# The first pass of a graph-network kernel: a chunk's small steps and held products in a later place of the queues

## The chip, the cores and the metric

One core of a Trainium2 chip runs the whole kernel. The metric is the device time of one launch in microseconds.

## What is computed

Four layers of a graph network share one adjacency matrix adj (4096 x 4096, float32) and node features x (4096 x 128):

```python
# three rounds of a graph MLP (u starts as x)
for _ in range(3):
    v = mlp(adj @ u, uv_W1, uv_b1, uv_W2, uv_b2, uv_W3, uv_b3)   # leaky_relu, slope 0.01
    u = mlp(adj @ v, vu_W1, vu_b1, vu_W2, vu_b2, vu_W3, vu_b3)
x = layernorm(x + v)
x = layernorm(x + relu(inv_deg * (A' @ x) @ W.T + b))            # A' = a*adj + (1-a)*I
x = layernorm(x + (x @ W_self.T + (adj @ x) @ W_neigh.T + b))
x = layernorm(x + filter2(relu(filter1(x))))                     # filter: adj @ (f * (adj @ (x @ W)))
```

The last round's u is not used, so there are 11 products of adj with a 4096 x 128 matrix (the kernel's stages 0 to 10: uv, vu, uv, vu, uv_norm, conv1, conv2, filter1, relu, filter2, out).

## The kernel before, in words

**Numbers as pairs.** Each row of adj is scaled by a power of two and split in two float16 values, head and tail (value minus head). x is split likewise, chunk by chunk. A product is then three float16 matmuls for each 128 rows of depth (lines 1008 to 1010): head with head, head with tail, tail with head.

**Units.** The 4096 nodes are 8 chunks of 512, a chunk is 4 rows of 128. Row t = 4i + j is row j of chunk i. Each row has 8 blocks q of 512 columns. A block (i, c) of adj is 512 x 512, as 4 pieces.

**First pass (this is where the change is).** For each row t and each block q, in this order of work: SyncE loads the row in four parts (2 MB), three rows ahead. ScalarE sums magnitudes of the next row (`row_magnitudes`, L563), VectorE makes the row's scale (`row_scales`, L718 to 712) and scales three parts (`scale_part`, L729), ScalarE the fourth (L572). TensorE transposes a block (`transpose`, L1019) three blocks ahead of where it multiplies (LEAD = 3, with TURNED = 4 banks). ScalarE writes the head of it (`heads`, L595), VectorE the tail (`tails`, L735), SyncE stores head and tail to adjT in HBM for the later stages (`store_piece`). TensorE multiplies it (`multiply`) into the accumulator acc0 for stage 0. All four engines run a loop over (t, q) and meet by semaphores only; each queue is worked off in the order in which it is written.

**A chunk's end.** When the 32 blocks of chunk i-1 are multiplied, VectorE makes z from acc0 (`z_of_first`, L784), and TensorE may write acc0 again only after that (the wait on s_z ahead of `multiply` at j = 0, q = 0). Then come the small steps of the chunk, in the loops of the next chunk i: TensorE layer1, ScalarE layer1 (L610), TensorE layer2, ScalarE layer2 (L618), TensorE layer3, VectorE bias3 (L812), ScalarE layer3 (L630, the new x of the chunk), VectorE chunk_largest (L884), GpSimd's reduction over partitions (L534), VectorE chunk_scale (L707 to L712), ScalarE x_head (L649), VectorE x_tail (L897). At (3, 2) TensorE broadcasts the rows' scales (L1161), which ScalarE copies (L684). The bank m0 serves the broadcast and the three layers in turn.

**Stage 1 in the first pass.** Stage 1 needs adj times the new x. Where the new x of a chunk c is there, the first pass also does that product for blocks just made. For c up to i-2 TensorE does it block by block, a row at a time ("regions", `region`, at q = c, banks gathered[0] and [1] in turn), and VectorE adds them (`add_regions`, L755 and L758). The blocks (i-1, i-2) and (i-1, i-1) cannot wait in the ring, so they are held in four slots of their own and multiplied whole in the next chunk, as 12 matmuls with 512 columns (`held`, `whole`), and VectorE adds 128 x 512 (`add_whole`, L765 or L769). `first_sweep` lists these fills in order; a fill's place in the list says which of the two banks it takes, and fill n waits until fill n-2 is added. Slots 10 and 11 are loaded with blocks of the second pass after their last held product (`load_block`).

**After the pass** 606 products of the later stages follow, with blocks loaded from adjT.

Of the kernel before, what the change touches and what calls it, by code (L numbers as in the profile page):

```python
# [10 lines left out]
CHUNKS = NODES // CHUNK  # L11
# [14 lines left out]
REGIONS = 3  # L26
# [81 lines left out]
def first_sweep():  # L108

    fills = []  # L110
    for t in range(TILES):
        i, j = divmod(t, ROWS)
        if j == 0 and i >= 2:
            fills.append(("held", i - 1, i - 2))
        if j == 3 and i >= 1:
            fills.append(("held", i - 1, i - 1))
        for c in range(0, i - 1, REGIONS):
            fills.append(("regions", t, range(c, min(c + REGIONS, i - 1))))
    return fills


FILLS = first_sweep()
N0 = len(FILLS)

# [127 lines left out]
def build(nc, adj, x, mats, cols, rowvecs, filters, alpha, out):  # L252
# [11 lines left out]
    with ExitStack() as ctx:  # L264
# [291 lines left out]
        def _(act):  # L556
# [100 lines left out]
            for t in range(TILES):  # L657
                i, j = divmod(t, ROWS)
                for q in range(CHUNKS):
                    if t == 0:  # L660
                        act.wait_ge(s_xscale, 1)
                        nc.scalar.activation(x_parts[:, 0, rows(q), 0, :], x_f32[:, rows(q), :], ACT.Copy,
                                             scale=x_scale[:, 0, 0:1]).then_inc(s_xhead, 1)
                    heads(t, q)
                    if t + 1 < TILES:
                        if q < PARTS:
                            row_magnitudes(t + 1, q)
                        if q == 6:
                            scale_part(t + 1)
                        if q == 7:  # L670
                            diagonal(t + 1)
                    if i and (j, q) == (0, 4):
                        if i == 1:
                            act.wait_ge(s_w, 16 * 5)
                        layer1(i - 1)
                    if i and (j, q) == (0, 7):
                        layer2(i - 1)
                    if i and (j, q) == (1, 3):
                        layer3(i - 1)
                    if i and (j, q) == (1, 7):  # L680
                        x_head(i - 1)
                    if (j, q) == (3, 4):
                        act.wait_ge(s_bcast, i + 1)
                        nc.scalar.activation(undo_row[:, i, :], m0[:, :], ACT.Copy).then_inc(s_undo, 1)  # L684

# [18 lines left out]
        def _(dve):  # L704
# [27 lines left out]
            def tails(t, q):  # L732
                dve.wait_ge(s_head, CHUNKS * t + q + 1)
                to = piece(t, q)
                nc.vector.tensor_tensor(to[:, :, 1, :], tiles3(turned[(CHUNKS * t + q) % TURNED][:, :]), to[:, :, 0, :],  # L735
                                        ALU.subtract).then_inc(s_tail, 1)
# [24 lines left out]
            def add_whole(n, src, s, i, c, first):  # L761

                dve.wait_ge(s_fill, n + 1)
                if first:
                    nc.vector.tensor_scalar(y_part[:, i, :], src, x_undo[:, s % 2, c:c + 1], None,  # L765
                                            ALU.mult).then_inc(s_evict, 1)
                else:
                    dve.wait_ge(s_evict, evictions(n))
                    nc.vector.scalar_tensor_tensor(y_part[:, i, :], src, x_undo[:, s % 2, c:c + 1], y_part[:, i, :],  # L769
                                                   ALU.mult, ALU.add).then_inc(s_evict, 1)  # L770
# [8 lines left out]
            def z_of_first(f):  # L779
                i = f  # L780
                dve.wait_ge(s_mult, CHUNKS * ROWS * (i + 1))
                dve.wait_ge(s_undo, i + 1)
                z_free(f)
                nc.vector.scalar_tensor_tensor(z[:, :], acc0[:, :], x_undo[:, 0, 0:1], undo_row[:, i, :],  # L784
                                               ALU.mult, ALU.mult).then_inc(s_z, 1)
# [127 lines left out]
                         s_xexp, s_xundo, s_xscale, 1)  # L913
            dve.wait_ge(s_xscale, 1)

            for t in range(TILES):
                i, j = divmod(t, ROWS)
                for q in range(CHUNKS):
                    if i and (j, q) == (0, 0):
                        z_of_first(i - 1)  # L920
                    if t == 0:
                        dve.wait_ge(s_xhead, q + 1)
                        nc.vector.scalar_tensor_tensor(x_parts[:, 0, rows(q), 1, :], x_f32[:, rows(q), :],
                                                       x_scale[:, 0, 0:1], x_parts[:, 0, rows(q), 0, :],
                                                       ALU.mult, ALU.subtract).then_inc(s_xtail, 1)
                    tails(t, q)
                    if q == 0:
                        scale_part(t, 2)
                    if t + 1 < TILES:
                        if q == 3:  # L930
                            row_scales(t + 1)
                        if q == 4:
                            scale_part(t + 1, 0)
                        if q == 6:
                            scale_part(t + 1, 1)
                    if (j, q) == (3, 1):
                        degrees(i)
                    if q == 1 and j == 0 and i >= 2:
                        n = FILLS.index(("held", i - 1, i - 2))
                        add_whole(n, gathered[n % 2][:, :], 1, i - 1, i - 2, i == 2)  # L940
                    if q == 1 and j == 3 and i >= 1:
                        n = FILLS.index(("held", i - 1, i - 1))
                        add_whole(n, gathered[n % 2][:, :], 1, i - 1, i - 1, i == 1)
                    for c in range(0, i - 1, REGIONS):
                        cs = range(c, min(c + REGIONS, i - 1))
                        if q == cs[-1] + 2:
                            add_regions(FILLS.index(("regions", t, cs)))
                    if i and (j, q) == (1, 2):
                        if i == 1:
                            dve.wait_ge(s_w, 16 * 5)  # L950
                        bias3(i - 1)
                    if i and (j, q) == (1, 4):
                        chunk_largest(i - 1)
                    if i and (j, q) == (1, 6):
                        chunk_scale(i - 1)
                    if i and (j, q) == (2, 0):
                        x_tail(i - 1)
            z_of_first(CHUNKS - 1)

            steps = [0]  # L960
# [44 lines left out]
        def _(pe):  # L1005
# [138 lines left out]
            for t in range(TILES):  # L1144
                i, j = divmod(t, ROWS)
                for q in range(CHUNKS):
                    g = CHUNKS * t + q
                    if g + LEAD < CHUNKS * TILES:
                        transpose((g + LEAD) // CHUNKS, (g + LEAD) % CHUNKS)
                    if t == 0:  # L1150
                        pe.wait_ge(s_xtail, q + 1)
                    if (j, q) == (0, 0) and i >= 2:
                        held(i - 1, i - 2)
                    if (j, q) == (3, 0) and i >= 1:
                        held(i - 1, i - 1)
                    if (j, q) == (3, 2):
                        pe.wait_ge(s_diag, ROWS * (i + 1))
                        if i:
                            pe.wait_ge(s_new, i)
                        for r in range(ROWS):  # L1160
                            last = nc.tensor.matmul(m0[:, r * P:(r + 1) * P], ones[:, :], diag[:, r, :],  # L1161
                                                    start=True, stop=True)
                        last.then_inc(s_bcast, 1)
                    pe.wait_ge(s_tail, g + 1)
                    if q < i - 1:
                        if (j, q) == (0, 0):
                            pe.wait_ge(s_xtail, parts_made(1, i - 2))
                        region(t, q)
                    if i and (j, q) == (0, 0):
                        pe.wait_ge(s_z, i)  # L1170
                    multiply(t, q)
                    if i and (j, q) == (0, 3):
                        if i == 1:
                            pe.wait_ge(s_w, 16 * 5)
                        layer1(i - 1)
                    if i and (j, q) == (0, 6):
                        layer2(i - 1)
                    if i and (j, q) == (1, 1):
                        layer3(i - 1)

            for n in range(NPROD + STEPS):
# [44 lines left out]
```

## Time and profile before

| | us |
|---|---|
| median of 3 runs | 2181.68 (2180.76 to 2181.76) |
| the profiled execution | 2181.41 |
| its span | 2179.6 |
| TensorE busy | 2123.2 (97%) |
| VectorE busy | 1159.6 (53%) |
| ScalarE busy | 476.2 (22%) |
| GpSimd busy | 47.6 (2%) |

The span is the time from the first to the last instruction of the profiled execution; what lies around it is 1.8 us. Busy times are unions of an engine's instructions. Instructions of TensorE overlap, so the distance from one start to the next says more of it than the duration of one. In a timeline a row gives the start, the duration, the engine, the line, the operation, its operands and, in brackets, how long the engine had stood and for whom.

### The profile page before, as it was taken

How to read it: one execution, taken by the hardware profiler on the slowest of the kernel's cores; microseconds unless marked ns; L12 is line 12 of the kernel's file. 1: busy time of each engine (PE TensorE's matmuls, PEld its weight loads, DVE VectorE, ACT ScalarE, POOL GpSimd, SP SyncE). 2: the span in 40 equal slices, each digit the busy share in tenths (PEclk: the TensorE clock that was granted, in tenths of full speed). 3: DMA queues.
4: the chain of work that ended last, by engine and by line, in shares of the span. 5: the costliest groups of instructions: out<-in, count | busy, mean ns of one | idle time of the engine just before them, and what ended most of it. 6: DMA issues, size and time to landing. Idle time of an engine off the chain costs nothing.

```text
span 2179.6 us, 33757 instructions
## 1 busy us (share of the span) xinstructions
PE 2123.2 (97%) x13556; PEld 1189.2 (55%) x13556; DVE 1159.6 (53%) x2412; ACT 476.2 (22%) x874; POOL 47.6 (2%) x114
## 2 busy tenths in 40 slices
PE   5899999999999999999999999999999999999998
PEld 5788888865444444544444444454454444444444
DVE  7887777754434333433653674474353353344356
ACT  7877776622001101200210110010000000000000
POOL 0000000000000000000000000000000000000000
PEclk9999999999999999999999999999999999999999
DMA  9999998793662564576256456547626635746693
GB/s 339 364 335 306 295 289 281 249 329 131 252 251 104 207 236 177 194 258 257 86 207 249 150 218 248 197 171 269 262 110 233 265 158 213 262 181 232 251 368 133
DMA packets 114169, 507.58 MB, mean 233 GB/s; under 512 B 12768, under 2 KB 18272, under 8 KB 70112
## 3 DMA queue, kind: packets, MB, share of 16 engines
q1 hardware_dynamic: 112096, 499.14, 63.4%
q0 software_dynamic: 1920, 6.29, 0.9%
q8 instruction: 109, 1.79, 0.3%
q14 instruction: 44, 0.36, 0.0%
HBM read 434.08 MB, written 71.30 MB: 232 GB/s over the span
## 4 chain that ended last, share of the span: by engine, by line
PE 88%; DVE 7%; ACT 3%; issue 2%; ACTq 0%; POOL 0%; DVEq 0%; POOLq 0%
PE bank L1008 26%; PE bank L1010 26%; PE bank L1009 26%; PE bank L1019 3%; ACT ysum L563 2%; DVE blocks L729 2%; PE bank L1104 2%; PE bank L1089 2%; PE bank L1082 2%; DVE blocks L735 2%; ACT blocks L595 1%; PE bank L1137 1%; DVE y_part L769 0%; PE bank L1135 0%; PE bank L1133 0%
## 5 line engine op out<-in xcount | busy, mean ns | idle before, releaser
L1008 PE MATMUL bank<-blocks,x_parts 128*128 128x512 f16 (+1 forms) x3836 | 1181.5, 323 | 29.6 <-DVE blocks L735 29.5
L1009 PE MATMUL bank<-blocks,x_parts 128*128 128x512 f16 (+1 forms) x3836 | 1180.8, 323 | 0.0
L1010 PE MATMUL bank<-blocks,x_parts 128*128 128x512 f16 (+1 forms) x3836 | 1180.1, 323 | 0.0
L769 DVE SCALAR_TENSOR_TENSOR y_part<-bank,x_undo,y_part 128x512 f32<-128x512 f32 x545 | 408.5, 749 | 721.0 <-PE bank L1010 721.0
L1008 PEld LDWEIGHTS bank<-blocks,x_parts 128*128 128x128 f16 x3836 | 375.8, 98 | 335.3 <-DVE blocks L735 35.9
L1009 PEld LDWEIGHTS bank<-blocks,x_parts 128*128 128x128 f16 x3836 | 375.9, 98 | 297.6 <-issue 21.9
L1010 PEld LDWEIGHTS bank<-blocks,x_parts 128*128 128x128 f16 x3836 | 375.9, 98 | 292.2
L649 ACT ACTIVATE x_parts<-x_f,x_scale 128x512 f16<-128x512 f32 x80 | 57.7, 722 | 670.3 <-DVE x_scale L712 670.3
L735 DVE TENSOR_TENSOR blocks<-bank,blocks 128x512 f16<-128x512 f32 x256 | 170.5, 684 | 45.0 <-ACT blocks L595 44.6
L1019 PE MATMUL bank<-ident,blocks 128*128 128x128 f32 x1024 | 158.8, 279 | 18.1 <-DVE blocks L729 17.9
L595 ACT ACTIVATE blocks<-bank 128x512 f16<-128x512 f32 x256 | 149.4, 600 | 35.8 <-PE bank L1019 35.1
L563 ACT ACTIVATE ysum<-blocks 128x1024 bf16<-128x1024 f32 x128 | 136.2, 1064 | 3.9 <-DMA blocks<-adj 3.9
L1019 PEld LDWEIGHTS bank<-ident,blocks 128*128 128x128 f32 x1024 | 111.6, 143 | 28.0 <-issue 21.2
L729 DVE TENSOR_SCALAR_CACHE_REDUCE blocks<-blocks,row_scale 128x1024 f32<-128x1024 f32 x96 | 121.9, 1271 | 0.0
L610 ACT ACTIVATE h<-bank,col 128x512 f32<-128x512 f32 x40 | 27.2, 681 | 397.6 <-PE bank L1082 397.6
L765 DVE TENSOR_SCALAR y_part<-bank,x_undo 128x512 f32<-128x512 f32 x74 | 55.4, 749 | 78.0 <-PE bank L1010 78.0
L897 DVE SCALAR_TENSOR_TENSOR x_parts<-x_f,x_scale,x_parts 128x512 f16<-128x512 f32 x80 | 60.1, 751 | 62.6 <-ACT x_parts L649 62.6
L534 POOL PARTITION_ALL_REDUCE all_max<-part_max x81 | 28.7, 355 | 1968.6 <-DVE part_max L884 1960.7
L884 DVE TENSOR_REDUCE part_max<-x_f 128x1 f32<-128x512 f32 x80 | 54.6, 683 | 18.2 <-ACT x_f L630 17.4
L643 ACT ACTIVATE std<-spread,eps_c 128x4 f32<-128x4 f32 x32 | 9.5, 297 | 235.4 <-DVE spread L860 235.4
L792 DVE TENSOR_TENSOR z<-y_part,undo_row 128x512 f32<-128x512 f32 x72 | 49.9, 693 | 7.5
L1104 PEld LDWEIGHTS bank<-mat,h 128*128 128x128 f32 x320 | 41.5, 192 | 4.7
(86 smaller groups left out, 780.4 us busy)
## 6 DMA issues: line engine op xcount, KB each, us to landing
blocks<-adjT SPq DMA_DIRECT2D x343, 1024.0 KB, 4.8
blocks<-adj SPq DMA_DIRECT2D x128, 512.0 KB, 5.8
adjT<-blocks SPq DMA_DIRECT2D x256, 256.0 KB, 5.2
x_f<-x POOLq DMA_DIRECT2D x16, 256.0 KB, 5.1
x<-x_f POOLq DMA_DIRECT2D x8, 256.0 KB, 3.7
result<-x_f SPq DMA_DIRECT2D x8, 256.0 KB, 4.5
mat<-mats SPq DMA_DIRECT2D x1, 704.0 KB, 12.5
vec<-rowvecs SPq DMA_DIRECT2D x1, 256.0 KB, 5.4
```

The lines of the kernel that those rows point to most:

```text
L563: nc.scalar.activation(magnitudes[:, :], nat_part(t, h), ACT.Abs, scale=2.0 ** -SHRINK, accum_out=part_mean[:, h:h + 1]).then_inc(s_pmean, 1)
L595: nc.scalar.activation(piece(t, q)[:, :, 0, :], tiles3(turned[(CHUNKS * t + q) % TURNED][:, :]), ACT.Copy).then_inc(s_head, 1)
L649: nc.scalar.activation(x_parts[:, s % 2, rows(i), 0, :], x_f32[:, rows(i), :], ACT.Copy, scale=x_scale[:, s % 2, i:i + 1]).then_inc(s_xhea ...
L729: nc.vector.tensor_scalar(nat_part(t, h), nat_part(t, h), row_scale[:, j:j + 1], None, ALU.mult, ALU.add, accum_out=part_row_sum[:, j, h:h ...
L735: nc.vector.tensor_tensor(to[:, :, 1, :], tiles3(turned[(CHUNKS * t + q) % TURNED][:, :]), to[:, :, 0, :], ALU.subtract).then_inc(s_tail, 1)
L769: nc.vector.scalar_tensor_tensor(y_part[:, i, :], src, x_undo[:, s % 2, c:c + 1], y_part[:, i, :], ALU.mult, ALU.add).then_inc(s_evict, 1)
L897: nc.vector.scalar_tensor_tensor(x_parts[:, s % 2, rows(i), 1, :], x_f32[:, rows(i), :], x_scale[:, s % 2, i:i + 1], x_parts[:, s % 2, row ...
L1008: nc.tensor.matmul(to, x_parts[:, s % 2, k, 0, :], head, start=start, stop=False)
L1009: nc.tensor.matmul(to, x_parts[:, s % 2, k, 0, :], tail, start=False, stop=False)
L1010: return nc.tensor.matmul(to, x_parts[:, s % 2, k, 1, :], head, start=False, stop=stop)
L1019: last = nc.tensor.transpose(turned[g % TURNED][:, k * P:(k + 1) * P], nat[t % NATS][:, q * CHUNK + k * P:q * CHUNK + (k + 1) * P], ident[ ...
L1104: last = nc.tensor.matmul(to[:, j * P:(j + 1) * P], h2[:, j * P:(j + 1) * P], m(STAGES[s][:2] + "_W3"), start=True, stop=True)
```

## The change

In the loops of the first pass, with (j, q) for row and block:

| step | engine | before | after |
|---|---|---|---|
| z of the last chunk | VectorE | (0,0), ahead of the tail | (0,1), behind the tail and a held addition |
| layer 1 | ScalarE | (0,4) | (0,6) |
| layer 2 | TensorE, ScalarE | (0,6), (0,7) | (1,0), (1,2) |
| layer 3 | TensorE, ScalarE | (1,1), (1,3) | (1,5), (2,1) |
| bias3 | VectorE | (1,2) | (1,7) |
| chunk_largest, chunk_scale | VectorE | (1,4), (1,6) | (2,3), (2,7) |
| x_head, x_tail | ScalarE, VectorE | (1,7), (2,0) | (3,1), (3,3) |
| copy of the broadcast | ScalarE | (3,4) | (3,5) |
| held product (i-1, i-2), its addition | TensorE, VectorE | (0,0), (0,1) | (2,6), (3,1) |
| held product (i-1, i-1), its addition | TensorE, VectorE | (3,0), (3,1) | (3,6), (0,1) of the next chunk |

```diff
--- before.py
+++ after.py
@@ -110,12 +110,12 @@
     fills = []
     for t in range(TILES):
         i, j = divmod(t, ROWS)
-        if j == 0 and i >= 2:
+        for c in range(0, i - 1, REGIONS):
+            fills.append(("regions", t, range(c, min(c + REGIONS, i - 1))))
+        if j == 2 and i >= 2:
             fills.append(("held", i - 1, i - 2))
         if j == 3 and i >= 1:
             fills.append(("held", i - 1, i - 1))
-        for c in range(0, i - 1, REGIONS):
-            fills.append(("regions", t, range(c, min(c + REGIONS, i - 1))))
     return fills
 
 
@@ -669,17 +669,17 @@
                             scale_part(t + 1)
                         if q == 7:
                             diagonal(t + 1)
-                    if i and (j, q) == (0, 4):
+                    if i and (j, q) == (0, 6):
                         if i == 1:
                             act.wait_ge(s_w, 16 * 5)
                         layer1(i - 1)
-                    if i and (j, q) == (0, 7):
+                    if i and (j, q) == (1, 2):
                         layer2(i - 1)
-                    if i and (j, q) == (1, 3):
+                    if i and (j, q) == (2, 1):
                         layer3(i - 1)
-                    if i and (j, q) == (1, 7):
+                    if i and (j, q) == (3, 1):
                         x_head(i - 1)
-                    if (j, q) == (3, 4):
+                    if (j, q) == (3, 5):
                         act.wait_ge(s_bcast, i + 1)
                         nc.scalar.activation(undo_row[:, i, :], m0[:, :], ACT.Copy).then_inc(s_undo, 1)
 
@@ -913,17 +913,23 @@
                          s_xexp, s_xundo, s_xscale, 1)
             dve.wait_ge(s_xscale, 1)
 
+            def add_held(i, c):
+                n = FILLS.index(("held", i, c))
+                add_whole(n, gathered[n % 2][:, :], 1, i, c, c == 0)
+
             for t in range(TILES):
                 i, j = divmod(t, ROWS)
                 for q in range(CHUNKS):
-                    if i and (j, q) == (0, 0):
-                        z_of_first(i - 1)
                     if t == 0:
                         dve.wait_ge(s_xhead, q + 1)
                         nc.vector.scalar_tensor_tensor(x_parts[:, 0, rows(q), 1, :], x_f32[:, rows(q), :],
                                                        x_scale[:, 0, 0:1], x_parts[:, 0, rows(q), 0, :],
                                                        ALU.mult, ALU.subtract).then_inc(s_xtail, 1)
                     tails(t, q)
+                    if (j, q) == (0, 1) and i >= 2:
+                        add_held(i - 2, i - 2)
+                    if (j, q) == (0, 1) and i:
+                        z_of_first(i - 1)
                     if q == 0:
                         scale_part(t, 2)
                     if t + 1 < TILES:
@@ -935,26 +941,23 @@
                             scale_part(t + 1, 1)
                     if (j, q) == (3, 1):
                         degrees(i)
-                    if q == 1 and j == 0 and i >= 2:
-                        n = FILLS.index(("held", i - 1, i - 2))
-                        add_whole(n, gathered[n % 2][:, :], 1, i - 1, i - 2, i == 2)
-                    if q == 1 and j == 3 and i >= 1:
-                        n = FILLS.index(("held", i - 1, i - 1))
-                        add_whole(n, gathered[n % 2][:, :], 1, i - 1, i - 1, i == 1)
+                    if (j, q) == (3, 1) and i >= 2:
+                        add_held(i - 1, i - 2)
                     for c in range(0, i - 1, REGIONS):
                         cs = range(c, min(c + REGIONS, i - 1))
                         if q == cs[-1] + 2:
                             add_regions(FILLS.index(("regions", t, cs)))
-                    if i and (j, q) == (1, 2):
+                    if i and (j, q) == (1, 7):
                         if i == 1:
                             dve.wait_ge(s_w, 16 * 5)
                         bias3(i - 1)
-                    if i and (j, q) == (1, 4):
+                    if i and (j, q) == (2, 3):
                         chunk_largest(i - 1)
-                    if i and (j, q) == (1, 6):
+                    if i and (j, q) == (2, 7):
                         chunk_scale(i - 1)
-                    if i and (j, q) == (2, 0):
+                    if i and (j, q) == (3, 3):
                         x_tail(i - 1)
+            add_held(CHUNKS - 2, CHUNKS - 2)
             z_of_first(CHUNKS - 1)
 
             steps = [0]
@@ -1149,9 +1152,9 @@
                         transpose((g + LEAD) // CHUNKS, (g + LEAD) % CHUNKS)
                     if t == 0:
                         pe.wait_ge(s_xtail, q + 1)
-                    if (j, q) == (0, 0) and i >= 2:
+                    if (j, q) == (2, 6) and i >= 2:
                         held(i - 1, i - 2)
-                    if (j, q) == (3, 0) and i >= 1:
+                    if (j, q) == (3, 6) and i >= 1:
                         held(i - 1, i - 1)
                     if (j, q) == (3, 2):
                         pe.wait_ge(s_diag, ROWS * (i + 1))
@@ -1173,9 +1176,9 @@
                         if i == 1:
                             pe.wait_ge(s_w, 16 * 5)
                         layer1(i - 1)
-                    if i and (j, q) == (0, 6):
+                    if i and (j, q) == (1, 0):
                         layer2(i - 1)
-                    if i and (j, q) == (1, 1):
+                    if i and (j, q) == (1, 5):
                         layer3(i - 1)
 
             for n in range(NPROD + STEPS):
```

## Rows read from the trace of the kernel before

**Rows 1.** The page: span, busy times, busy tenths in 40 slices, granted clock.

```profile
span 2179.6 us, 33757 instructions
...
PE 2123.2 (97%) x13556; PEld 1189.2 (55%) x13556; DVE 1159.6 (53%) x2412; ACT 476.2 (22%) x874; POOL 47.6 (2%) x114
...
ACT  7877776622001101200210110010000000000000
...
PEclk9999999999999999999999999999999999999999
```

**Rows 2.** Windows, z to z: length; busy PE, PEld, DVE, ACT, POOL; clock; DMA share, GB/s.

```profile
67.44:117.78 50.34, 44.43 (x542) 37.92 (x541) 40.44 (x83) 41.31 (x82) 0.36 (x1) 1.00 1.00 355
117.78:170.13 52.35, 48.58 (x602) 41.75 (x601) 42.16 (x87) 41.42 (x82) 0.36 (x1) 1.00 0.97 327
170.13:225.36 55.23, 51.27 (x650) 44.44 (x649) 43.42 (x91) 41.61 (x82) 0.36 (x1) 1.00 0.95 306
225.36:282.76 57.40, 53.28 (x698) 47.23 (x697) 45.07 (x96) 41.72 (x82) 0.36 (x1) 1.00 0.91 298
282.76:342.00 59.24, 56.19 (x746) 49.85 (x745) 46.10 (x99) 42.31 (x82) 0.36 (x1) 1.00 0.91 288
342.00:402.75 60.75, 58.23 (x794) 52.61 (x793) 47.54 (x103) 42.16 (x82) 0.36 (x1) 1.00 0.89 284
402.75:463.63 60.88, 59.30 (x829) 53.91 (x828) 46.18 (x99) 34.03 (x66) 0.36 (x1) 1.00 0.77 245
```

**Rows 3.** Timeline of TensorE, rows 27 and 28, matmuls in between left out.

```profile
397.43 0.60 PE L1019 MATMUL bank<-ident,blocks 128*128 128x128 f32 x4
...
399.21 0.60 PE L1019 MATMUL bank<-ident,blocks 128*128 128x128 f32 x4
...
400.32 0.61 PE L1019 MATMUL bank<-ident,blocks 128*128 128x128 f32 x4
...
402.99 0.38 PE L1008 MATMUL bank<-blocks,x_parts 128*128 128x512 f16 x1
...
406.92 0.61 PE L1019 MATMUL bank<-ident,blocks 128*128 128x128 f32 x4
...
412.27 1.08 PE L1082 MATMUL bank<-z,mat 128*128 128x512 f32 x2
...
413.19 0.49 PE L1019 MATMUL bank<-ident,blocks 128*128 128x128 f32 x3
```

**Rows 4.** Waits of 0 to 455 us: in total, times, longest.

```profile
ACT h L610 <- PE bank L1082: 30.7, 7, 5.2
PE bank L1008 <- DVE blocks L735: 29.5, 46, 5.7
ACT x_parts L649 <- DVE x_scale L712: 22.6, 7, 4.0
...
ACT h L618 <- PE bank L1089: 9.9, 7, 2.0
...
ACT undo_row L684 <- PE bank L1161: 7.1, 6, 1.4
```

**Rows 5.** Timeline of ScalarE, chunk 6, the x head.

```profile
372.71 0.72 ACT L649 ACTIVATE x_parts<-x_f,x_scale 128x512 f16<-128x512 f32 x1 [4.01 <-DVE x_scale L712]
```

**Rows 6.** Timeline of VectorE, z at the end of chunk 6.

```profile
402.75 0.75 DVE L784 SCALAR_TENSOR_TENSOR z<-bank,x_undo,undo_row 128x512 f32<-128x512 f32 x1 [2.67 <-PE bank L1010]
```

**Rows 7.** Timeline of SyncE's queue, the pass's last loads.

```profile
461.51 6.88 SPq L488 DMA_DIRECT2D blocks<-adjT  x9
```

**Rows 8.** Busy time by window, columns as in rows 2.

```profile
45.00:60.00 15.00, 14.80 (x203) 13.60 (x201) 14.25 (x29) 15.00 (x32) 0.00 (x0) 1.00 1.04 409
```

**Rows 9.** Groups of VectorE in chunk 1: count, busy, mean ns, idle before.

```profile
L897 DVE SCALAR_TENSOR_TENSOR x_parts<-x_f,x_scale,x_parts 128x512 f16<-128x512 f32 x1 | 0.8, 750 | 0.0
L812 DVE TENSOR_TENSOR y<-bank,vec 128x512 f32<-128x512 f32 x1 | 0.7, 692 | 0.7 <-PE bank L1104 0.7
L884 DVE TENSOR_REDUCE part_max<-x_f 128x1 f32<-128x512 f32 x1 | 0.7, 682 | 0.0
```

## The prediction, made before the change was run

> I write (j,q) for row j of a chunk and block q of the row, and "chunk i" for rows 4i to 4i+3. Each engine has its own (j,q), and where they differ I say so.
>
> **What bounds it now.** The page first [rows 1]: TensorE is busy 97% of the span at a full granted clock, so what can be gained must lie where its busy time hides waits. ScalarE is busy in the first fifth only, where adj is read and split: the first pass, where the change is. I cut it at the instructions that make z, one at each chunk's end [rows 2]. From z to z a chunk takes 50.3, 52.4, 55.2, 57.4, 59.2, 60.8 and 60.9 us, 396.2 in all. ScalarE is busy 41.3 to 42.3 in each of the first six, VectorE 40.4 to 47.5.
>
> What does TensorE need? Its busy time is no measure, because the matmuls overlap. I take starts instead, from a stretch with no wait [rows 3]. Groups of transposes that start at 397.43, 399.21 and 400.32 are 1.78 us apart with a region product between them and 1.11 without. So a region costs 0.67, the twelve matmuls of a block 0.67 too, and the four transposes 0.44. Between 402.99 and 406.92 lie a held product, a region and a block, so a held product costs 3.93 - 1.34 = 2.59. Layer 1 takes 413.19 - 412.27 = 0.92; layer 2 has its shape; layer 3 is eight matmuls of the transposes' shape, 0.89; the broadcast I put at 0.2. A chunk i of 2 or more therefore needs 32 x 1.11 + 2 x 2.59 + 2.9 = 43.6, and 2.68 more for each region block, of which a row has i-1:
> - chunks 2 to 7: 46.3, 49.0, 51.6, 54.3, 57.0 and 58.4 (the last has 29 groups of transposes, 1.3 less), sum 316.6 against 345.8 measured, so 29.2 is lost: 6.1, 6.2, 5.8, 4.9, 3.8, 2.5.
> - chunk 1 (one held product, no region) needs 41.0 of TensorE and 41.3 of ScalarE, against 50.3: 9.0 is lost, and it is exactly ScalarE's idle time.
>
> So in chunk 1 ScalarE sets the pace, and later TensorE does, with losses. The waits say on what [rows 4]: seven times ScalarE stands 30.7 us in all for layer 1, 22.6 for the scale of the new x, 9.9 for layer 2, 7.1 for the broadcast. One case [rows 5]: at 372.71 it had stood 4.01 us for a scale that VectorE makes after tails, a part's scaling and regions. While it stands, no head is made. TensorE transposes only three blocks ahead and starves: 29.5 us of waits for tails.
>
> **The change, part by part.** It adds and removes no instruction; every matmul, activation, transfer and byte stays. What moves is order in four queues' terms:
>
> 1. *ScalarE's layer 1, (0,4) to (0,6)*, TensorE's stays behind (0,3). ScalarE now makes two more heads and scales a part before it asks. TensorE needs a region or none, a block and 0.92 after the transposes of (0,6): at most 2.3 us, of which the head and the scaling cover most. A wait of at most 1 us is left, with TensorE's next tail already made. Loss: 0, against 4.4 of ScalarE a chunk now [rows 4].
>
> 2. *Layer 2, TensorE (0,6) to (1,0), ScalarE (0,7) to (1,2); layer 3, (1,1) to (1,5), ScalarE (1,3) to (2,1).* TensorE finds h1 and h2 made. ScalarE, when three blocks ahead, still waits up to 1.8 us for layer 2: after (0,7)'s transposes TensorE has 0.67 + 0.44 + 1.34 + 0.92 = 3.4 to do, ScalarE a head and a row magnitude, 1.6. Queued behind is head (1,3), whose tail TensorE asks for 4.0 us after layer 2; activation, head and tail take some 1.9. Hidden, with 2.1 spare in late chunks; in chunk 2, where three of those blocks have no region, 0.8 spare.
>
> 3. *VectorE's bias (1,2) to (1,7), maximum (1,4) to (2,3), scale (1,6) to (2,7), x tail (2,0) to (3,3); ScalarE's x head (1,7) to (3,1).* The bias stands two blocks behind layer 3, not one. The scale is now asked for two blocks after it is made, during which ScalarE has a diagonal, two heads and two magnitudes, 3.9 us, against a tail, regions and the three tiny steps of the scale, 2.2 at most. The 22.6 us go. GpSimd's reduction keeps four blocks between maximum and scale; its queue holds nothing else that this pass wants.
>
> 4. *Held products, TensorE (0,0) to (2,6) and (3,0) to (3,6); their additions, VectorE (0,1) to (3,1), and (3,1) to (0,1) of the next chunk.* Same 2.59 each. The x parts that they read are made at (3,3) or a chunk earlier. Their banks were last added up a row before, so no new bank wait. What is new is behind them: the transposes of the row's last blocks come 2.59 later. ScalarE idles some 2 us there and VectorE 1.4 for the fill, as they do now.
>
> 5. *z, VectorE (0,0) to after tail (0,1) and a held addition.* TensorE may not overwrite the accumulator before it. Now z starts at 402.75, at once, since VectorE had stood 2.67 us for it [rows 6], and a held product hides it. That cover is gone: TensorE has only transposes and a region, 0.44 + 0.67 = 1.11, against z's 0.75 and the hand-over. Fits by some 0.3 from chunk 2 on, if VectorE has done tail (0,1) and the addition by then. The held product is filled 1.8 before the last block ends, so an addition of 0.75 leaves 1 us. At chunk 1's start there is no region: 0.4 lost, where now z and a tail together delay it.
>
> 6. *SyncE.* Its load into the second held slot waits for the last held product, now 1.3 us before the pass ends, where the first free issue was 2.1 before it [rows 7]. So 0.8 later, for a block used six products (15.5 us) into the second pass. Nothing, unless that pass runs short of data, which would cost at most the 0.8.
>
> **DMA as the next bound.** The pass moves 16.8 MB in a chunk. Between 45 and 60 us this trace moved 409 GB/s with the queues full [rows 8]: 41.0 us a chunk. Chunk 1 at 43 fits, barely. The Trainium skill (DMA: Bandwidth & Descriptors, the opening table) gives an HBM limit of about 358 GB/s per core. By that a chunk could not pass 46.9 us, and the estimated total would be about 4 us higher than mine. The trace exceeded that figure, so I go by the row.
>
> **The sum.** Chunk 1: 41.3 of ScalarE, plus a wait between 0 and one held product, 2.6; I take 1.5: 42.8, gain 7.5. Chunks 2 to 7: a loss between 0 (as in the stretch of [rows 3]) and 2.5 (the best chunk now) stays in each; I take 1.2, as half of either: 7.2 of 29.2 stays, gain 22.0. Together 29.5. The second pass, 2179.6 - 463.6 = 1716.0, stays. The profiled execution took 2181.4, the median of the runs is 0.3 more: 2181.4 - 29.5 = 2151.9, with that 0.3 **2152**. All bounds together give gains of 15 to 38.
>
> **Rivals.**
> - *A: VectorE's small steps become exposed.* z 0.75, bias 0.69, maximum 0.68 and x tail 0.75 [rows 6, 9] sum to 2.9 a chunk. Maximum and x tail now stand just where a row's scales and the next part's scaling bunch, 1.9 us. If nothing hides them, 7 x 2.9 = 20 comes back: 2172. For it: chunks 1 to 3 have 40 to 43 us of VectorE in about 47. Against: it idles 10 us or more a chunk, and TensorE leads by three blocks. With partial cases: 0.20.
> - *B: DMA stops at a lower rate.* If mixed reads and writes cannot hold more than the 355 GB/s of chunk 1 [rows 2], a chunk takes at least 47.3: chunk 1 gives 3.0 instead of 7.5: 2156. Against: the 409 of rows 8. This is also where the page's rule would put it, at 2156. 0.10.
> - *C: slower.* The thirteen held products stand in front of a row's last transposes. If the chain after them (head, two magnitudes, row scale, scaling of the next row's first part) reaches TensorE late by the whole 2.59 each time, 33.7 us come in, against 29.5 gained: 2186. It decides from 2.3 us a product. Against: counted from the fill, TensorE has the product's own block, six more and a layer before it asks, at least 0.67 + 6 x 1.11 + 0.92 = 8.3 us. The chain is a block and transposes (1.1), three heads, two magnitudes, row scale, tail and scaling, some 6 to 7 by estimate from one to two us of ScalarE a block. 0.05.
> - *D: no effect*, because TensorE's losses are VectorE's own row work and the small steps only show them: 2182. Against: rows without small steps run at pitch. 0.03.
>
> **How the numbers follow.** The forecast has 0.62, B 0.10, A and what lies between it and me 0.20. The range takes my bounds upward as far as full gains are plausible, 35 us, and downward the better half of A: 2146 to 2168. Within 0.2% (4.4 us, about what a measurement of this kernel can tell from no change) lies D with a little of A: 0.03. Slower 0.05, faster 0.92.
>
> **What would show it.** Right: z to z 43, 47 to 48, 50, 53, 55, 58 and 60 us; ScalarE's waits for layer 1 and scale near nothing; DMA above 380 GB/s in chunk 1; the second pass 1716 long. A: new waits of TensorE for tails at (2,4), (3,4) or after z. B: ScalarE waits for adj. C: waits for a scaled part after each held product. I am wrong in kind if chunks 5 to 7 gain more than chunks 1 to 3, or if the second pass changes.

## The result, and the profile after

The changed kernel takes 2154.4 us (median of 4 runs, 2153.2 to 2154.7) against 2181.7. The ratio is 0.9875, 95% interval 0.9861 to 0.9889: 27 us faster, where 29.5 was forecast. The profiled execution took 2154.6, its span is 2151.9, which is 27.7 less than before.

The page after:

```profile
span 2151.9 us, 33759 instructions
...
PE 2114.1 (98%) x13556; PEld 1190.5 (55%) x13556; DVE 1161.0 (54%) x2412; ACT 479.5 (22%) x874; POOL 47.6 (2%) x114
```

Against [rows 1] only TensorE's busy time is shorter, by 9, and no other engine did less. The same windows from z to z as in [rows 2], and behind them the rest of the span:

```profile
68.80:114.46 45.66, 42.79 (x538) 37.85 (x539) 40.61 (x83) 41.28 (x82) 0.36 (x1) 1.00 1.04 400
114.46:162.44 47.98, 47.28 (x602) 42.08 (x601) 42.21 (x88) 41.88 (x82) 0.36 (x1) 1.00 1.01 356
162.44:213.01 50.57, 49.87 (x650) 44.75 (x649) 43.71 (x91) 42.16 (x82) 0.36 (x1) 1.00 0.97 335
213.01:265.72 52.71, 52.16 (x698) 47.46 (x697) 45.23 (x95) 41.94 (x82) 0.36 (x1) 1.00 0.96 322
265.72:320.21 54.49, 54.49 (x746) 50.24 (x745) 46.36 (x99) 42.70 (x82) 0.36 (x1) 1.00 0.95 316
320.21:377.38 57.17, 57.17 (x794) 52.93 (x793) 47.76 (x104) 42.71 (x82) 0.36 (x1) 1.00 0.94 299
377.38:435.89 58.51, 58.51 (x829) 54.20 (x828) 44.30 (x96) 33.86 (x63) 0.36 (x1) 1.00 0.79 265
435.89:2151.90 1716.01, 1707.28 (x8180) 820.64 (x8178) 798.44 (x1660) 138.11 (x221) 43.54 (x97) 1.00 0.57 212
```

| chunk | TensorE's need | before | forecast | after |
|---|---|---|---|---|
| 1 | 41.0 | 50.3 | 42.8 | 45.7 |
| 2 | 46.3 | 52.4 | 47.5 | 48.0 |
| 3 | 49.0 | 55.2 | 50.2 | 50.6 |
| 4 | 51.6 | 57.4 | 52.8 | 52.7 |
| 5 | 54.3 | 59.2 | 55.5 | 54.5 |
| 6 | 57.0 | 60.8 | 58.2 | 57.2 |
| 7 | 58.4 | 60.9 | 59.6 | 58.5 |

(The forecast column is the prediction's own arithmetic: the need plus 1.2, and 42.8 for chunk 1.) The seven chunks together come to 367.1 against the forecast's 366.6, and the second pass stayed at 1716.0. The first z, however, is made at 68.80 and not at 67.44: 1.4 was lost ahead of chunk 1, give or take half a microsecond, by which this start varies from trace to trace (see the last section).

The waits of the first pass, after (0 to 428 us):

```profile
ACT blocks L595 <- PE bank L1022: 63.6, 72, 2.0
DVE blocks L735 <- ACT blocks L595: 28.9, 37, 2.7
...
PE bank L1011 <- DVE blocks L735: 9.4, 9, 5.5
...
ACT h L618 <- PE bank L1092: 6.1, 7, 1.3
...
PE bank L1011 <- DVE z L784: 1.9, 1, 1.9
...
ACT h L610 <- PE bank L1085: 1.6, 3, 0.5
...
ACT x_parts L649 <- DVE x_scale L712: 0.4, 1, 0.4
```

Against [rows 4]: ScalarE's 30.7 for layer 1 are 1.6, its 22.6 for the scale of the new x are 0.4, and TensorE's 29.5 for tails are 9.4. ScalarE still idles, now 63.6 us for transposes: it waits for the engine that sets the pace, and experiment 6 shows that it can spare time. One wait is new, 1.9 us of TensorE for z. These are the two engines there, at the end of chunk 0. VectorE:

```profile
67.00 1.27 DVE L729 TENSOR_SCALAR_CACHE_REDUCE blocks<-blocks,row_scale 128x1024 f32<-128x1024 f32 x1
...
68.19 0.69 DVE L735 TENSOR_TENSOR blocks<-bank,blocks 128x512 f16<-128x512 f32 x1
68.80 0.74 DVE L784 SCALAR_TENSOR_TENSOR z<-bank,x_undo,undo_row 128x512 f32<-128x512 f32 x1
```

and TensorE:

```profile
67.23 0.61 PE L1022 MATMUL bank<-ident,blocks 128*128 128x128 f32 x4
69.69 0.22 PE L1011 MATMUL bank<-blocks,x_parts 128*128 128x128 f16 x1 [1.86 <-DVE z L784]
```

z starts without a wait of VectorE, so it was VectorE that came late: a scaling of 1.2 and a tail of 0.6 stand ahead of z, and there is no region to hide it.

### The profile page after: what moved, and what is told of

It reads as the page before. It is cut to its first block, busy times and chain, and to the rows that moved or that the text cites. A ratio compares the mean times of both kernels' runs of the same rounds, so it can differ in the third digit from the quotient of the medians.

```text
span 2151.9 us, 33759 instructions
## 1 busy us (share of the span) xinstructions
PE 2114.1 (98%) x13556; PEld 1190.5 (55%) x13556; DVE 1161.0 (54%) x2412; ACT 479.5 (22%) x874; POOL 47.6 (2%) x114
## 4 chain that ended last, share of the span: by engine, by line
PE 91%; DVE 5%; ACT 2%; issue 1%; POOL 0%; ACTq 0%; DVEq 0%; POOLq 0%
PE bank L1011 27%; PE bank L1013 27%; PE bank L1012 27%; PE bank L1022 4%; PE bank L1107 2%; PE bank L1092 2%; PE bank L1085 2%; ACT ysum L563 1%; DVE blocks L729 1%; DVE blocks L735 1%; PE bank L1140 1%; DVE y_part L769 0%; ACT blocks L595 0%; PE bank L1138 0%; PE bank L1136 0%
## 5 line engine op out<-in xcount | busy, mean ns | idle before, releaser
L1022 PE MATMUL bank<-ident,blocks 128*128 128x128 f32 x1024 | 158.0, 278 | 17.9 <-DVE blocks L729 17.9
L884 DVE TENSOR_REDUCE part_max<-x_f 128x1 f32<-128x512 f32 x80 | 54.6, 683 | 18.2 <-ACT x_f L630 17.4
```

Source lines behind the costliest of these rows:

```text
L1022: last = nc.tensor.transpose(turned[g % TURNED][:, k * P:(k + 1) * P], nat[t % NATS][:, q * CHUNK + k * P:q * CHUNK + (k + 1) * P], ident[ ...
```

## The experiments

Eleven kernels. Lengths of chunks are distances between the starts of z in each trace, as above.

**1. Only the held products moved (held_only).** All small steps and z where they were before. The held additions and the list of fills move as in the change; shown are TensorE's lines.

```diff
-                    if (j, q) == (0, 0) and i >= 2:
+                    if (j, q) == (2, 6) and i >= 2:
                         held(i - 1, i - 2)
-                    if (j, q) == (3, 0) and i >= 1:
+                    if (j, q) == (3, 6) and i >= 1:
                         held(i - 1, i - 1)
```

> All small steps and z stand where they stood before, only the held products and their additions are moved. Theory S (the small steps' waits are the loss, the place of the held products is worth little): ScalarE's wait for layer 1 falls by up to 2.6 us a chunk from chunk 2 on, because no held product stands ahead of layer 1, but TensorE's stall behind it was only 0.4 and stays; z has lost its cover and costs up to 0.9 at each of six chunk starts. Time about 2179 us (2174 to 2184). Theory H (held products ahead of the layers make the waits): about half of the gain or more, 2168 us or less.

Measured: 2187.7 us, 1.0033 of the kernel before (1.0020 to 1.0045). It is slower than before, by 7, which is outside both expectations. Every chunk from 2 on is 0.8 to 1.2 longer than before. Theory H falls. Theory S was right that no gain lies here and wrong on the size: it put z at up to 0.9 at six ends, and experiment 4 finds 1.2 to 1.3 at each of seven, 8.5 in all. Two things changed here at once, the place of the products and the cover of z. With that price of z, the 6.3 that the chunks grew in all leave a gain of some 2 for the products' place, far from the half of the gain that H needs. VectorE's wait for z in this kernel is the sign (it was 12.9 in all before):

```profile
DVE z L784 <- PE bank L1013: 27.9, 7, 5.3
```

**2. The first held product moved back (first_held_back).** TensorE's product, VectorE's addition (now behind z) and the place in the list of fills.

```diff
-                    if (j, q) == (2, 6) and i >= 2:
+                    if (j, q) == (0, 0) and i >= 2:
                         held(i - 1, i - 2)
...
-                    if (j, q) == (3, 1) and i >= 2:
+                    if (j, q) == (0, 1) and i >= 2:
                         add_held(i - 1, i - 2)
```

> The changed kernel, with the held product (i-1, i-2) back at (0,0) of TensorE and its addition at (0,1). Theory S: chunks 4 to 7 keep their length (TensorE has no idle there), z is covered again, chunks 2 and 3 move by 0.5 us at most: 2154.4, give or take 1.5. Theory H: 6 x 1.5 us or more come back: 2163 or more.

Measured: 2156.1 us. Chunks 2, 3, 4 and 5 are 1.1, 0.95, 0.5 and 0.3 longer than after the change, 6 and 7 are equal to 0.01. So with the small steps moved, the place of this held product is worth 1.7 us by the medians and 2.9 by the chunks, all of it in chunks 2 to 5, which take 0.2 to 1.7 more than TensorE's need. Theory S was right in kind, with at most 0.5 in chunks 2 and 3 too small a size, and theory H falls. It belongs to the change, but it is no source of the gain.

**3. Layers 1 and 2 back (layers12_back).** TensorE's layer 2 to (0,6), ScalarE's layers to (0,4) and (0,7).

```diff
-                    if i and (j, q) == (0, 6):
+                    if i and (j, q) == (0, 4):
                         if i == 1:
                             act.wait_ge(s_w, 16 * 5)
                         layer1(i - 1)
-                    if i and (j, q) == (1, 2):
+                    if i and (j, q) == (0, 7):
                         layer2(i - 1)
```

> The changed kernel with layers 1 and 2 back at their old places in TensorE's and ScalarE's queues, the rest as changed. Theory S: ScalarE stands again 3 to 4 us a chunk for layer 1 and 1.3 for layer 2; chunk 1, which ScalarE paces, is 3 to 4 us longer, the later six by two stalls of 0.44 each: about 2163 us. Rival X (only the chain of the scale of the new x matters): within 1 us of the changed kernel, 2155.

Measured: 2166.5 us, so these two steps are worth 12.1 by the medians and 13.5 by the chunks. Rival X falls. Chunk 1 is 3.0 longer, as expected; chunks 2 to 5 are 2.0 to 2.3 longer where two stalls of 0.44 each were expected, 6 and 7 0.8. The waits of this kernel's first pass say why:

```profile
PEld bank L1011 <- DVE blocks L735: 20.9, 43, 2.1
...
PE bank L1011 <- DVE blocks L735: 17.9, 26, 5.5
```

Two stalls a chunk were too few: there are 26 of the matmuls against 9 after the change, 8.5 us more, and in chunks 2 to 5 they are three or four each. The weight loads (PEld), which wait for the same tails, stand 20.9 us against 7.0. That is 13.9 more, close to the 13.5 by which the chunks grew. The other steps (layer 3, bias, maximum, scale, x parts) are what remains between this kernel's steps and experiment 1's; they were not moved by themselves.

**4. z ahead of the tail again (z_first).**

```diff
                 for q in range(CHUNKS):
+                    if i and (j, q) == (0, 0):
+                        z_of_first(i - 1)
...
-                    if (j, q) == (0, 1) and i:
-                        z_of_first(i - 1)
```

> The changed kernel with z back at (0,0) of VectorE, ahead of the tail. Theory S: at the end of chunk 0 the 1.9 us that TensorE stands for z become 1.0 as before the change, since z no longer waits behind a tail, a scaling and another tail; at the other six ends z and a tail take 1.35 against TensorE's 0.44 of transposes ahead of the region that wants the tail, so 0.9 is lost at each: 2154.4 - 0.9 + 5.4 = about 2159. Rival Z (TensorE's lead of three blocks takes it up, or z was late everywhere): 2151 to 2154.

Measured: 2160.2 us. The first z starts 2.0 earlier, at 66.83, and each of the seven chunks is 1.2 to 1.3 longer. The end of chunk 6 in this kernel, VectorE and then TensorE:

```profile
382.72 0.75 DVE L784 SCALAR_TENSOR_TENSOR z<-bank,x_undo,undo_row 128x512 f32<-128x512 f32 x1 [4.69 <-PE bank L1013]
383.38 0.68 DVE L735 TENSOR_TENSOR blocks<-bank,blocks 128x512 f16<-128x512 f32 x1
```

```profile
382.51 0.61 PE L1022 MATMUL bank<-ident,blocks 128*128 128x128 f32 x4
384.12 0.23 PE L1011 MATMUL bank<-blocks,x_parts 128*128 128x128 f16 x1 [1.00 <-DVE blocks L735]
```

VectorE stands 4.69 us with the tail of (0,0) queued behind, then TensorE stands 1.0 for that tail. In the change the tail is made during those 4.69.

**5. z between the two (z_after_tail0).** z at (0,0), behind the first tail.

```diff
-                    if (j, q) == (0, 1) and i:
+                    if (j, q) == (0, 0) and i:
                         z_of_first(i - 1)
```

> The changed kernel with z at (0,0) of VectorE, behind the tail of (0,0) instead of behind that of (0,1). Theory T (z is paid by what stands ahead of it or behind it within the 1.1 us of transposes and region): the region's tail is made, z is asked for at once; TensorE's 1.9 us at the end of chunk 0 fall to 0.4 to 1.0, the other ends stay: 2153 to 2154.5. Rival Z2 (VectorE stands waiting for the last block with row work queued behind it, and that is what z ahead of the tail cost): two thirds of that loss remain, 2157 or more.

Measured: 2156.7 us. The first z starts at 66.63, 2.2 earlier than after the change, but each chunk is 0.6 longer (0.60, 0.73, 0.60, 0.59, 0.60, 0.58, 0.60). Theory T was right on the end of chunk 0, where TensorE now stands 0.5 for z, and wrong on the rest: half of z_first's price is what stands behind z (a scaling and the tail of (0,1)), not only what TensorE asks for next. By the bound of 2157 set for Z2 neither is confirmed; the loss is about half of z_first's, where Z2 said two thirds.

**6 and 7. One more activation, or copy, in each row (act_extra, dve_extra).** Neither leaves anything out; both write a tile that is not read. Shown is ScalarE's; the lines left out at the mark are waits.

```diff
                     heads(t, q)
+                    if i and q == 5:
...
+                        nc.scalar.activation(spare[:, :], mat[:, 0:4, :].rearrange("p m f -> p (m f)"),
+                                             ACT.Copy).then_inc(s_spare, 1)
```

> The changed kernel with one more activation of 128x512 (about 0.6 us) on ScalarE in each row from row 4 on, behind the head of block 5, that writes a tile nobody reads. Theory P (ScalarE paces chunk 1, TensorE the rest): chunk 1 grows by 2.4, chunks 2 to 4 by 0 to 1 each, chunks 5 to 7 by nothing: 2157 to 2159. Rival Q (ScalarE is on the path in every chunk): 28 x 0.6 = 17, 2171.

> The same addition on VectorE, a copy of 128x512 behind the tail of block 5. Theory P: VectorE has 5 us idle in chunk 1 and 6 to 14 later, so only the scaling of a part behind it comes later, for which TensorE stands 0.35 in some rows of chunks 1 and 2: 0 to 2 us in all, 2154 to 2156.5. Rival V (VectorE and not ScalarE paces the early chunks): 2.4 or more in chunk 1 and as much in chunk 2, 2159 or more.

Measured: 2153.6 us each, no slower than the changed kernel. One such activation took 0.62 us, one copy on VectorE 0.42. With the copies chunk 1 is 0.2 longer, and no other chunk differs by more than 0.01. Chunk 1 of act_extra:

```profile
68.97:114.63 45.66, 42.78 (x538) 37.84 (x539) 40.63 (x83) 43.17 (x86) 0.35 (x1) 1.00 1.04 399
```

ScalarE's busy time rose from 41.3 to 43.2 and the chunk stayed at 45.66. So ScalarE does not pace chunk 1 as a whole, which theory P had taken over from the prediction: P's 2.4 fall. Rivals Q and V fall too.

**8. A held product computed twice (held_twice).** The second time into the same bank, with the same result. `held` hands the count on to `whole`, which repeats its 12 matmuls.

```diff
                     if (j, q) == (2, 6) and i >= 2:
-                        held(i - 1, i - 2)
+                        held(i - 1, i - 2, 2)
```

> The changed kernel with the held product (i-1, i-2) computed twice into the same bank, 12 more matmuls of 512 columns in each of chunks 2 to 7. Theory P: each costs its own 2.59 and no more, a little less in chunks 2 and 3 where TensorE has 1.6 idle: 12 to 15.5, so 2166 to 2170. Rival C of the prediction (the chain behind a held product is late): clearly more than 2.59 each, 2175 or more.

Measured: 2169.1 us. Chunks 2 to 7 are longer by 2.58, 2.60, 2.58, 2.59, 2.59 and 2.59: exactly the 2.59 of one product, read from [rows 3]. Even twice the held time in front of a row's last transposes starves nobody, and at this place TensorE's waits in chunks 2 and 3 are not slack that further matmuls could fill, where theory P expected a little less than 2.59. The prediction's rival C falls: for the product at (2,6) by this kernel, for the one at (3,6) by chunks 5 to 7 after the change, which hold both and take within 0.2 of TensorE's need.

**9. The same activation as in 6, behind block 1 (act_extra_q1).**

```diff
-                    if i and q == 5:
+                    if i and q == 1:
```

> The changed kernel with one more activation of 128x512 on ScalarE in each row, as in the run with it behind block 5, but behind the head of block 1. Theory L (what still paces chunks 1 to 3 is a loop from row to row: ScalarE's four magnitudes of the next row, VectorE's row scale, a tail and the scaling of a first part, TensorE's transposes; whatever stands in it counts, whatever stands behind it does not): chunk 1 grows by about 0.5 a row, 2 us, chunks 2 and 3 by 1 to 2 each, chunks 5 to 7 by nothing: 2157 to 2160. Rival M (TensorE paces every chunk, ScalarE has slack anywhere): 2154 to 2155 again.

Measured: 2156.7 us, 3.1 more than with it behind block 5. Chunk 1 is 46.85 long, 1.2 more than after the change; chunks 2 to 5 are 0.5, 0.5, 0.5 and 0.3 longer, 6 and 7 are not. The direction is theory L's and rival M falls, the size is about half of what L said. The same work costs nothing at one place of the row and something at another, as it must if the loop that L describes is on the path. Here it is in VectorE's timeline of the changed kernel, row 6:

```profile
94.20 0.16 DVE L718 TENSOR_REDUCE row_mean<-part_mean 128x1 f32<-128x4 f32 x1 [0.34 <-ACT ysum L563]
...
94.85 0.69 DVE L884 TENSOR_REDUCE part_max<-x_f 128x1 f32<-128x512 f32 x1
95.45 0.68 DVE L735 TENSOR_TENSOR blocks<-bank,blocks 128x512 f16<-128x512 f32 x1
96.05 1.27 DVE L729 TENSOR_SCALAR_CACHE_REDUCE blocks<-blocks,row_scale 128x1024 f32<-128x1024 f32 x1
```

and TensorE beside it:

```profile
96.19 0.23 PE L1011 MATMUL bank<-blocks,x_parts 128*128 128x128 f16 x1 [0.58 <-DVE blocks L735]
97.39 0.66 PE L1022 MATMUL bank<-ident,blocks 128*128 128x128 f32 x4 [0.35 <-DVE blocks L729]
```

VectorE waits 0.34 for ScalarE's last magnitude, then makes the scale, then the maximum of the chunk, which the change put just there, then a tail and the scaling. TensorE stands for both.

**10. Three small moves on VectorE (chain_clear).**

```diff
+                    if (j, q) == (0, 0) and i == 1:
+                        z_of_first(0)
...
-                    if (j, q) == (0, 1) and i:
+                    if (j, q) == (0, 1) and i >= 2:
                         z_of_first(i - 1)
...
-                    if i and (j, q) == (2, 3):
+                    if i and (j, q) == (2, 2):
                         chunk_largest(i - 1)
...
-                    if i and (j, q) == (3, 3):
+                    if i and (j, q) == (3, 2):
                         x_tail(i - 1)
```

> The changed kernel with three small moves on VectorE: z of chunk 0 at (0,0) behind the first tail (the other z stay), the maximum from (2,3) to (2,2), the x tail from (3,3) to (3,2), so that neither stands between a row's scales and the scaling of its first part. Theory L: z gives 1.6 (chunk 1 then ends as early as with every z there), and maximum and x tail give up to 0.6 for each row where TensorE waits, 1 to 2 us over chunks 1 to 3: 2151 to 2152.5. Rival M: only the 1.6 of z, 2152.8 to 2153.5.

Measured: 2150.5 us, 0.9858 of before (0.9843 to 0.9873), a little better than expected. The first z starts 1.55 earlier than after the change; chunks 1 to 4 are shorter by 0.1, 0.6, 0.6 and 0.5, chunks 5 to 7 equal within 0.01. That bears out the loop, in chunks 2 to 4; maximum and x tail were moved together, so which of them stood in it more is not shown.

**11. Magnitudes one block earlier in addition (magnitudes_early).** The row scales and the scaling of the parts move with them, and maximum and x tail stand at (2,4) and (3,4).

```diff
-                        if q < PARTS:
-                            row_magnitudes(t + 1, q)
+                        if q < PARTS - 1:
+                            row_magnitudes(t + 1, q + 1)
+                        if q == 7 and t + 2 < TILES:
+                            row_magnitudes(t + 2, 0)
...
-                        if q == 3:
+                        if q == 2:
                             row_scales(t + 1)
-                        if q == 4:
+                        if q == 3:
                             scale_part(t + 1, 0)
```

> The same kernel, with in addition ScalarE's magnitudes one block earlier (the first part of a row's at block 7 of the row before), VectorE's row scales at block 2, the scaling of the parts at blocks 3 and 5, and maximum and x tail at (2,4) and (3,4). Theory L: the loop has a block of slack and falls off the path; chunks 2 to 4 then lose under 0.5 each instead of 1.1 to 1.7, chunk 1 comes to 43 to 44: 2148 to 2150.5. Rival M: no difference from the kernel with the three small moves, or slower where the scaling now delays a tail: 2152 or more.

Measured: 2149.2 us, 0.9852 of before (0.9837 to 0.9867), the fastest, though the medians of experiments 10 and 11 are no further apart than their intervals; the chunks tell them apart. Its chunks 1 and 2:

```profile
66.58:111.80 45.22, 42.87 (x542) 37.94 (x541) 42.12 (x86) 42.82 (x86) 0.36 (x1) 1.00 1.04 403
111.80:159.00 47.20, 46.88 (x602) 42.05 (x601) 42.22 (x87) 41.90 (x82) 0.36 (x1) 1.00 1.01 369
```

The waits of TensorE for a scaled part are gone but for the start and one of 0.3 in chunk 1, and chunks 3 and 4 are 0.4 and 0.25 shorter than in experiment 10. But chunk 1 is 45.2 and not 43 to 44, so the loop is only a small part of what it loses. What the rest is stays open.

One rival was not tested. In chunk 1 the core moves 403 GB/s at a DMA share of 1.04, near the 409 of [rows 8]. Over 45.22 us that is 18.2 MB, for which 409 GB/s would need 44.6 us, an estimate from these two rows. So DMA may be what holds chunk 1 near 45. Against it: no engine waits for adj in this chunk. ScalarE's waits for adj rose to 8.4 us (3.5 after the change), but all of them lie before 60 us.

## Why the prediction was right, and where it missed

- **What bounds it**: right. TensorE's need, counted from starts, is a floor that the trace meets: chunks 5 to 7 need 54.3, 57.0 and 58.4 by count and take 54.5, 57.2 and 58.5, in this kernel and within 0.01 us in the two that beat it.
- **Steps 1 to 3, the small steps**: right in mechanism. Experiments 1 and 4 differ in them and the copy of the broadcast alone: 2187.7 against 2160.2, 27.5 us. Layers 1 and 2 are worth 12.1 where z stands as in the change (experiment 3). The prediction's 29.5 us of TensorE's waits for tails were those of the matmuls alone, 5.7 of them in one wait at the start. In chunks 2 to 7 of the kernel before, the weight loads stood 5.3, 5.5, 5.9, 4.6, 3.9 and 2.5 us for tails, which follows the 6.1, 6.2, 5.8, 4.9, 3.8 and 2.5 that the prediction counted as lost; the matmuls stood only 17.4 in all. Who sizes such a loss from waits should read both.
- **Step 4, the held products**: no bank wait, no starving, as said (experiment 8). That their place changes nothing was off by a little: in the new order the place of the first gives 2 to 3 us (experiment 2).
- **Step 5, z**: right from chunk 2 on, where TensorE never waits for z. Its fear for the cover was justified, since in the kernels where z comes first it costs 1.2 a chunk. The loss at the end of chunk 0 was mis-sized: 0.4 in step 5 and nothing in the sum, where TensorE stood 1.9 for z. I had counted only TensorE's cover and not that VectorE was behind there, with 1.8 us of scaling and tail ahead of z.
- **Step 6 and DMA**: step 6 was right, the second pass is 1716.0 long as before. In chunk 1 the core moved 400 GB/s, so rival B, a stop near 355, falls. The Trainium skill's limit of about 358 GB/s per core (DMA: Bandwidth & Descriptors, the opening table) was exceeded here as well, by that row; the measurement decides. But the floor of 41.0 us was worked out from 16.8 MB, and the rows of chunk 1 give more: 355 x 50.34 = 17.9 MB before and 400 x 45.66 = 18.3 MB after. At 409 GB/s the latter needs 44.6 us, by the same kind of estimate, so "fits, barely" at 43 does not hold for what was moved there.
- **The sum**: two terms were mis-sized and nearly cancel; that the total came so close is luck. Chunk 1 was put at 42.8 and took 45.7: I took ScalarE's busy time for a floor with one held product of doubt, and experiment 6 shows that ScalarE had 2 us to spare there. That the 9.0 lost in chunk 1 were "exactly ScalarE's idle time" was no evidence: the chunk's length less ScalarE's busy time is its idle time in any case. What paces chunk 1 is not shown: the loop of experiments 9 to 11 is a small part of it, and DMA is an untested rival. For chunks 2 to 7 I left 7.2 of loss and 4.8 stayed (321.4 against 316.6), 1.7 and 1.6 in chunks 2 and 3 and 0.1 in chunk 7, not 1.2 everywhere. So 24.4 + 4.7 - 1.4 (the late first z) = 27.7, against 22.0 + 7.5.
- **Rival A** was true in small: the maximum at (2,3) and the x tail at (3,3) do stand in the path in chunks 1 to 4. Experiment 10 gets 3.9 us back by the medians; in the traces 1.6 are the first z, which varies by itself, and 1.8 are chunks 1 to 4, against the 20 of the rival.

## What to carry to other kernels

Where engines are worked by queues written out by hand, a small step should stand so late that its input is already there, and the work queued behind it should be listed with it: here that, with z and the held products moved to suit, was worth 1.3% without one instruction less. The floor of the pacing engine comes from distances between starts in a stretch without waits, not from busy times. To learn what an engine can spare, add a dummy instruction at two places of the loop; total idle time does not tell it.

## What was not expected of the hardware

- ScalarE was idle only 4.4 of 45.7 us in chunk 1, and 28 more activations of 0.6 us, one in each row, cost nothing at block 5, yet about 2 to 3 us at block 1.
- The start of the first z varied between 67.98 and 68.97 among seven kernels that are the same up to there (the changed one and experiments 2, 3 and 6 to 9), while chunks 6 and 7 repeat to 0.01 us in those whose work there is the same. Differences of a microsecond or two should be read from the chunks and not from the totals.
